# A graph attention and adjacency kernel: another order of searches and fetches, another layout of the rest slots, list sums moved and cut in pieces

## The edit

The first two searches stand ahead of `pair_keys` on VectorE. The list sums `own_sum` are a copy on ScalarE, and the addend comes from one more product with the identity on TensorE. Rest slot s goes to partition 8 (s mod 16) + s div 16 in place of partition s. `add_lists` works on quarters of 512 columns, and `own_weights` waits for each quarter. The last norm group of four tiles is two groups of two. The orders of calls on all engines differ; GpSimd's is shown in full, and from the others a part.

```diff
+        SLOT_STEP = 8
+        HP = P + SLOT_STEP * (REST - 1)
...
+        hpad = sb("hpad", [P, 4, HP], F16)
+        slot_no = sb("slot_no", [P, HP], F32)
...
-        NORMS = ((0, 4), (4, 8), (8, 12), (12, 16))
+        NORMS = ((0, 4), (4, 8), (8, 12), (12, 14), (14, 16))
...
+            pool.iota(slot_i, [[1, HP // SLOT_STEP], [P // SLOT_STEP, SLOT_STEP]], base=1, channel_multiplier=0).then_inc(iota_set, 1)
```

GpSimd's order:

```diff
             load_tile(2)
             load_tile(3)
             load_tile(4)
@@ -541,71 +546,71 @@
             load_tile(8)
             load_tile(9)
             load_tile(10)
+            load_tile(11)
+            add_first(1)
+            add_second(0)
+            load_tile(12)
+            load_tile(13)
+            add_second(1)
+            load_tile(14)
             gather_rest(0)
-            load_tile(11)
-            gather_rest(1)
-            load_tile(12)
-            gather_rest(2)
-            add_first(1)
-            load_tile(13)
             add_first(2)
-            add_second(0)
-            add_first(3)
-            gather_rest(3)
-            load_tile(14)
-            add_second(1)
             load_tile(15)
-            add_first(4)
-            add_second(2)
             list_rows(0)
             list_rows(1)
+            add_first(3)
             list_columns(0)
+            add_first(4)
+            gather_rest(1)
+            gather_rest(2)
+            add_first(5)
             list_rows(2)
+            list_rows(3)
+            add_second(2)
+            gather_rest(3)
             add_second(3)
+            list_rows(4)
+            gather_rest(4)
+            add_second(4)
             list_columns(1)
-            add_first(5)
-            add_second(4)
-            list_rows(3)
-            gather_rest(4)
+            gather_rest(5)
             list_columns(2)
-            list_rows(4)
+            list_rows(5)
             list_columns(3)
-            list_rows(5)
             list_columns(4)
-            gather_rest(5)
+            gather_rest(6)
             add_second(5)
             list_columns(5)
-            gather_rest(6)
+            add_first(6)
             edge_x()
-            add_first(6)
+            add_first(7)
             gather_rest(7)
-            add_first(7)
             add_second(6)
             add_first(8)
+            add_second(7)
+            edge_nbr_x()
+            add_first(9)
+            add_second(8)
             gather_rest(8)
-            add_second(7)
             gather_rest(9)
-            add_second(8)
-            add_first(9)
+            gather_rest(10)
             add_first(10)
             add_first(11)
+            gather_rest(11)
             add_second(9)
+            add_second(10)
+            add_second(11)
+            gather_rest(12)
             add_first(12)
-            edge_nbr_x()
-            add_second(10)
-            gather_rest(10)
             add_first(13)
-            gather_rest(11)
-            gather_rest(12)
-            add_second(11)
             add_first(14)
             add_second(12)
             gather_rest(13)
+            gather_rest(14)
+            gather_rest(15)
             add_second(13)
             add_second(14)
-            gather_rest(14)
             add_first(15)
-            gather_rest(15)
             add_second(15)
             edge_w()
```

TensorE:

```diff
@@ -644,7 +649,10 @@
                 if n >= 6:
                     pe.wait_ge(hit_set, QP)
                 for J in range(4 * g, 4 * g + 4):
-                    last = pe.matmul(bank[:, 6 + b, (J % 4) * P:(J % 4 + 1) * P], a8[:, J, blk(b)], ident16[:], start=True, stop=True)
+                    pe.matmul(bank[:, 6 + b, (J % 4) * P:(J % 4 + 1) * P], a8[:, J, blk(b)], ident16[:], start=(J == 4 * g),
+                              stop=False, skip_group_check=True)
+                last = pe.matmul(bank[:, 6 + b, :], ident16[:], a8[:, b, 4 * g * P:4 * (g + 1) * P], start=False, stop=True,
+                                 skip_group_check=True)
                 last.then_inc(own_tr, 1)
 
             def rest_places(n):
@@ -657,7 +665,7 @@
                 pe.wait_ge(hpad_set, n + 1)
                 for t in range(t0, t1):
                     for k in range(REST):
-                        at = REST - 1 - k
+                        at = SLOT_STEP * (REST - 1 - k)
                         last = pe.matmul(bank[:, 5, NT + 2 * t:NT + 2 * t + 2], hpad[:, t - t0, at:at + P],
                                          payload[:, t - t0, k, :], start=(k == 0), stop=(k == REST - 1))
                 last.then_inc(rest_mm, 1)
@@ -671,8 +679,9 @@
...
             def own_weights(n):
                 if n == 0:
-                    pe.wait_ge(lists_added, OT)
                     pe.wait_ge(r_set, 1)
+                if n % 2 == 0:
+                    pe.wait_ge(lists_added, OT * (n // 2 + 1))
                 if n >= 2:
                     pe.wait_ge(w_saved, n - 1)
...
             pe.wait_ge(consts, 1)
-            low_rows(0)
-            low_rows(1)
             column_sums(0)
             column_sums(1)
+            low_rows(0)
             own_columns(0)
+            low_rows(1)
             own_columns(1)
...
-            row_sums(5)
             live_rows()
             spread_live()
+            row_sums(6)
             turn_edges()
-            row_sums(6)
             row_sums(7)
             project_edges()
-            row_sums(8)
             own_weights(0)
             own_weights(1)
+            row_sums(8)
             own_weights(2)
             own_y(0)
+            row_sums(9)
             own_y(1)
             own_y(2)
+            row_sums(10)
+            own_weights(3)
+            own_weights(4)
             edge_scores()
-            own_weights(3)
+            row_sums(11)
             own_y(3)
-            own_weights(4)
-            row_sums(9)
-            row_sums(10)
+            own_weights(5)
+            own_y(4)
+            row_sums(12)
+            own_y(5)
             edge_sums()
-            edge_nbr_sums()
-            own_weights(5)
-            row_sums(11)
-            row_sums(12)
-            own_y(4)
             own_weights(6)
             own_weights(7)
+            edge_nbr_sums()
+            row_sums(13)
+            own_y(6)
+            row_sums(14)
+            row_sums(15)
             edge_shares()
-            own_y(5)
-            row_sums(13)
-            row_sums(14)
-            own_y(6)
             own_y(7)
             own_y(8)
             own_y(9)
-            row_sums(15)
             own_y(10)
             own_y(11)
+            own_y(12)
             patch()
-            own_y(12)
             last_y(0)
             last_y(1)
```

ScalarE and VectorE:

```diff
+            def own_sum(n):
+                b, g = n % OT, n // OT
+                act.wait_ge(own_tr, n + 1)
+                act.activation(s_list[:, b, 4 * g * P:4 * (g + 1) * P], bank[:, 6 + b, :], ACT.Copy, saturate=False).then_inc(summed, 1)
+
...
@@ -1299,8 +1324,8 @@
                 mark(dve.tensor_tensor(upto[:, ts], bank[:, 5, ts], c2[:, ts], ALU.add))
                 link(dve.tensor_scalar(place[:, ts], bank[:, 5, ts], float(REST), None, ALU.add))
                 dve.tensor_tensor(hpad[:, 0:w, :],
-                                  place[:, ts].rearrange("p (t o) -> p t o", o=1).broadcast_to((P, w, P + REST - 1)),
-                                  iota[:, 0:P + REST - 1].rearrange("p (o m) -> p o m", o=1).broadcast_to((P, w, P + REST - 1)),
+                                  place[:, ts].rearrange("p (t o) -> p t o", o=1).broadcast_to((P, w, HP)),
+                                  slot_no[:].rearrange("p (o m) -> p o m", o=1).broadcast_to((P, w, HP)),
                                   ALU.is_equal).then_inc(hpad_set, 1)
 
...
-            def own_sum(n):
-                b, g = n % OT, n // OT
-                ms = slice(4 * g * P, 4 * (g + 1) * P)
-                dve.wait_ge(own_tr, n + 1)
-                dve.tensor_tensor(s_list[:, b, ms], a8[:, b, ms], bank[:, 6 + b, :], ALU.add, saturate=False).then_inc(summed, 1)
...
-            def add_lists(b):
-                dve.wait_ge(list_scaled, b + 1)
-                second = lbuf[:, OT + b, :]
-                link(dve.scalar_tensor_tensor(second, second, l_dinv[:, S1 + b:S1 + b + 1], lbuf[:, b, :], ALU.mult, ALU.add))
-                dve.scalar_tensor_tensor(lbuf[:, b, :], s_list[:, b, :], l_dinv[:, b:b + 1], second, ALU.mult,
-                                         ALU.add).then_inc(lists_added, 1)
+            def add_lists(c):
+                dve.wait_ge(list_scaled, OT)
+                at = slice(4 * c * P, 4 * (c + 1) * P)
+                for b in range(OT):
+                    second = lbuf[:, OT + b, at]
+                    link(dve.scalar_tensor_tensor(second, second, l_dinv[:, S1 + b:S1 + b + 1], lbuf[:, b, at], ALU.mult, ALU.add))
+                    dve.scalar_tensor_tensor(lbuf[:, b, at], s_list[:, b, at], l_dinv[:, b:b + 1], second, ALU.mult,
```

(258 more changed lines are left out.)

1 line of the change is left out of this document (removed).

## The computation

```python
# x: 2048 x 512 f32; adj: 2048 x 2048 of 0 and 1, about 2 ones off the diagonal per row, and a full diagonal
x = layernorm(x + L0(x, adj, pairs, Wq, bq, Wk, bk))
x = layernorm(x + L1(x, adj, adj))

def L0(x, agg, pairs, ...):            # attention over the edges of agg
    q = (x[sub] @ Wq.T + bq).reshape(-1, 8, 64)
    k = (x[obj] @ Wk.T + bk).reshape(-1, 8, 64)        # 10000 pairs (sub, obj)
    scores = zeros(8, n, n).at[:, sub, obj].set((q * k).sum(-1) / 8)
    scores = where(1 - agg, -inf, scores); scores[:, i, i] = 1e-7
    return softmax(scores).sum(0) / 8 @ x

def L1(x, C, A):                       # called with C = A = adj
    S = (A + A.T) / 2 + I
    d = S.sum(1) ** -0.5
    return C @ (d[:, None] * S * d[None, :]) @ x
```

## The kernel as it stood

| | before |
|---|---|
| time, median of 3 runs | 221.19 us (219.49 to 222.95) |
| the profiled execution's own time | 223.69 us |
| its span, slowest core | 221.7 us |
| spans of the 8 cores | 208.1 to 221.7 us |
| busy TensorE, VectorE, ScalarE, GpSimd | 121.7, 161.1, 86.1, 94.7 us |
| moved by DMA | 31.12 MB, mean 140 GB/s |
| searches (FIND_INDEX8), 16 | 36.7 us |

### Its profile

The page is one execution under the profiler, slowest core; times in us unless marked ns, Lnnn a source line. Parts: engine busy times, 40 slices in busy tenths (PEclk is TensorE's granted clock), DMA queues, the critical chain, the costliest instruction groups (busy, mean ns, idle before and its releaser), DMA issues.

```text
span 221.7 us, 2437 instructions; the slowest of 8 cores (208.1 to 221.7 us)
## 1 busy us (share of the span) xinstructions
PE 121.7 (55%) x756; PEld 57.6 (26%) x756; DVE 161.1 (73%) x476; ACT 86.1 (39%) x101; POOL 94.7 (43%) x89
## 2 busy tenths in 40 slices
PE   0004806824090297948231508998843959999920
PEld 0002305412050152414111203244420433343400
DVE  4139999999997969996995328999830969964260
ACT  2893973622069111030690338116540414404020
POOL 7100500288481078714347606996878752100000
PEclk9999999999999999596555555999995895899985
DMA  6899999479999969995997746317799756000011
GB/s 73 70 78 86 109 89 88 116 67 127 167 158 248 318 155 237 245 258 112 247 333 212 179 165 168 83 38 132 141 241 296 160 128 173 9 0 0 3 52 53
DMA packets 15335, 31.12 MB, mean 140 GB/s; under 512 B 3878, under 2 KB 5926, under 8 KB 14358
## 3 DMA queue, kind: packets, MB, share of 16 engines
q0 software_dynamic: 9152, 21.63, 57.1%
q1 hardware_dynamic: 6164, 9.26, 12.5%
HBM read 49.27 MB, written 2.62 MB: 234 GB/s over the span
## 4 chain that ended last, share of the span: by engine, by line
DMA 34%; DVE 30%; PE 13%; issue 7%; POOL 5%; another core or an unknown queue 5%; ACT 2%; SPq 1%; POOLq 0%; DVEq 0%
DMA lbuf<-in_adj,nbr_u 12%; DVE nbr_u L1276 10%; PE bank L703 8%; DMA w_f<-in_adj_t,rest_i 6%; DMA w_f<-in_adj,rest_i 6%; DMA diag_t<-in_diag 5%; DMA v<-in_x,nbr_u 5%; DVE w_f L1410 2%; DVE lbuf L1377 2%; DVE lbuf L1378 2%; DVE stats L1388 2%; PE bank L669 2%; POOL lbuf L478 1%; DVE v L1386 1%
## 5 line engine op out<-in xcount | busy, mean ns | idle before, releaser
L1276 DVE FIND_INDEX8 nbr_u<-ones,a 128x8 uint32<-128x2056 uint8 x16 | 36.7, 2294 | 0.0
L492 POOL DMA_INDIRECT v<-in_x,nbr_u x16 | 27.3, 1703 | 17.9 <-DMA v<-in_x,nbr_u 13.1
L669 PE MATMUL bank<-gbuf,spread 128*128 128x512 f32 x32 | 23.2, 838 | 15.9 <-DMA gbuf<-in_x,rest_i 15.9
L502 POOL DMA_INDIRECT gbuf<-in_x,rest_i x16 | 19.7, 1230 | 21.7 <-DVE rest_i L1312 17.6
L703 PE MATMUL bank<-v,w_f 128*128 128x512 f32 x52 | 25.8, 637 | 1.4 <-DVE w_f L1410 1.4
L484 POOL DMA_INDIRECT v<-in_x,nbr_u x16 | 16.3, 1020 | 19.5 <-DVE nbr_u L1276 15.5
L1106 ACT ACTIVATE bank<-x,rows 128x512 f32<-128x512 f32 x16 | 11.0, 686 | 33.8 <-DVE v L1386 26.0
L627 PE MATMUL bank<-ge,key_l 20*128 20x512 f16 x20 | 10.6, 612 | 18.6 <-DVE key_r L1269 18.6
L1010 ACT ACTIVATE sgn<-bank,half_p 128x500 fp8e4<-128x500 f32 x20 | 12.6, 675 | 19.3 <-PE bank L627 10.7
L1317 DVE TENSOR_SCALAR spread<-iota,rest_f 128x128 f32<-128x128 f32 x16 | 4.8, 299 | 15.1 <-remote 9.3
L478 POOL DMA_INDIRECT lbuf<-in_adj_t,nbr_u x4 | 6.5, 1631 | 19.0 <-DMA lbuf<-in_adj,nbr_u 18.7
(11 more groups left out here) (309 smaller groups left out, 272.7 us busy)
## 6 DMA issues: line engine op xcount, KB each, us to landing
a<-in_adj POOLq DMA_DIRECT2D x16, 256.0 KB, 11.9
x<-in_x SPq DMA_DIRECT2D x8, 512.0 KB, 18.1
w_rows<-w_f SPq DMA_DIRECT2D x8, 256.0 KB
a<-in_wq_t SPq DMA_DIRECT2D x1, 1024.0 KB
a<-in_wk_t SPq DMA_DIRECT2D x1, 1024.0 KB
v<-in_x,nbr_u POOLq DMA_INDIRECT x32
out_dram<-x_own SPq DMA_DIRECT2D x2, 256.0 KB, 2.6
gbuf<-in_x,rest_i POOLq DMA_INDIRECT x16, 4.6
```

The costliest lines, as they stand in the source:

```text
L492: pool.indirect_dma_start(v32[:, t, :], None, x_pad, bass.IndirectOffsetOnAxis(ap=u32(nbr_u[:, t, 1:2]), axis=0), bounds_check=N - 1, oob_ ...
L502: pool.indirect_dma_start(gbuf[:, t % NG, :], None, x_pad, bass.IndirectOffsetOnAxis(ap=u32(rest_i[:, t:t + 1]), axis=0), bounds_check=N - ...
L669: pe.matmul(bank[:, 2 + t % 2, :], spread[:, t % 4, :], gbuf[:, t % NG, :], start=False, stop=True, skip_group_check=True).then_inc(s_mm, 1)
L1276: dve.max_index(nbr_u[:, J, :], ones8[:], a8[:, J, :].bitcast(U8)).then_inc(found, 1)
```

## Forecast, written ahead of the run

No single limit: VectorE searches to 75 us, row fetches to 130 us, TensorE at the end. 221.2 - 5 (searches) - 6 (spread slots) + 1 (new orders) = 211 us, list pieces counted as nothing; range 203 to 219.

## On the chip

Faster: a run takes 4.1% less time than it did.

| | before | after |
|---|---|---|
| time, median of the runs | 221.72 us (219.49 to 222.95, 4 runs) | 212.04 us (211.35 to 217.78, 4 runs) |
| ratio after / before | | 0.9585, 95% interval 0.9483 to 0.9688 |
| time of the profiled execution | 223.69 us | 211.83 us |
| its span, slowest core | 221.7 us (core 3) | 209.9 us (core 7) |
| spans of the 8 cores | 208.1 to 221.7 us | 199.1 to 209.9 us |

The kernel is faster by 4.1% (3.1 to 5.2%), 9 to 10 us. In some executions one die or one core runs slower, whatever the kernel; these are in the medians but in no ratio, and the trace of the ninth experiment is of one, of which only landings, one start and TensorE's clock are used.

The account below looks back on a forecast made before the run.

Parts of the forecast that it names:

- 6 us of gain from the spread rest slots: Two successive rest fetches on the chain, 13.16 and 13.78 us, fall to 10.6 us or somewhat less each: 6 us.
- 1 us of loss from all the new orders: Allowance in the sum for the changed orders of calls: 1 us added to the forecast time.
- The first two searches ahead of the pair keys save 5 us: Two searches of about 2.5 us fit in VectorE's wait until 14.6 us, so searches end some 5 us earlier.
- The lists in pieces bring TensorE's own weights up to 7 us forward, and none of it reaches the end: TensorE needs only a quarter of the list adding before beginning: up to 7 us earlier there, counted for nothing.
- From 182 us on TensorE's work is unchanged and fills the time, so only an earlier start of it counts: Last stage: TensorE busy 26.47 of 27 us from 182 to 209 us; only head start reaching it counts.
- postponed gathers then starve TensorE: Part of the no-gain case: earlier starts only queue fetches, late gathers hold TensorE, about 222 us; within 2% given 0.14.
- Total traffic bounds the fetches (the case for no gain): DMA engines already busy 0.78 from 100 to 130 us; unchanged traffic binds, about 222 us; within 2% given 0.14.

Follow-up runs that it names:

- the ninth experiment: Rest slots on every fourth partition in place of every eighth, in the kernel before with two searches ahead of the pair keys and spread slots: 214.24 us, ratio 0.9659.

## Afterwards

### Why the prediction was right in the total and wrong in its terms

The forecast was 211 us, and 212.04 us was measured: 4.1% faster (interval 3.1 to 5.2%). The total is right by luck: two wrong terms cancel, 6 us of gain from the spread rest slots, which did not come, and 1 us of loss from all the new orders, one of which brought 6.5 us.

**The main cause is the new order of GpSimd's fetches**, which the forecast priced, together with all other orders, as a loss of 1 us. With searches ahead and spread slots but all orders old, the kernel took 219.46 us; with GpSimd's new order added, and nothing else, 212.92 us, as fast as the whole change (ratios to before 0.9823 and 0.9612, the whole change 0.9585). The other way round, the whole change with GpSimd's old order took 227.08 us, slower than before (ratio 1.0257). What happens can be read in TensorE's waits: with the old order it stands still in the middle of the last stage (from the first `own_weights` to the last product) for the rest rows of tile 10, 9.5 us on the slowest core of the kernel with searches ahead and spread slots, 6.6 us in the kernel before. GpSimd issues that fetch at 160.5 us, behind other fetches, such as those of the first neighbours of tiles 11 and 12, that are needed later; with its new order it issues it at 145.7 us, and that wait is gone. The new order has a price: a wait of 4.7 us on the slowest core, for the rest rows of tile 8, now stands ahead of the first own weights, which start 6.7 us later (medians over the cores). The stage behind them went from 62.2 to 52.0 us at about the same TensorE work of 50 us, so the last product ends 3.8 us earlier on the median core and 7.1 us earlier on the slowest one. The whole list counts, not one call: with that fetch alone moved ahead, a wait of 7.7 us for the next fetch took its place, and the kernel took 216.12 us. Which other calls of the list matter was not taken apart further.

Point by point:

- *The first two searches ahead of the pair keys save 5 us.* Right in mechanism, somewhat too large: alone they gave 3.6 us (ratio 0.9836). What VectorE waits for until 14.6 us is by name the transfer of `in_diag`, which the keys need with the pairs; that changes nothing in the sum. The gain lies on the slower cores, where the last search started at 73 to 74 us and now starts at 67 to 70 us. In the changed kernel most of the 5 us head start is lost again in waits for loads of adjacency rows: GpSimd waits 16 us for a fetch of neighbours (15.9 to 16.3 us on the eight cores) ahead of the load of tile 14, and putting the keys first again moved the last search by only 1 us there.
- *Spread rest slots save 6 us.* This is the step that failed. In the changed kernel packed slots took 210.59 us, no slower; in the kernel before, searches ahead took 217.76 us without and 219.46 us with the spreading (ratios 0.9836 and 0.9823). The two fetches of whole matrix rows by the rest slots, which were to fall from 13.2 and 13.8 us to 10.6 us or less, landed after 12.4 and 12.7 us there. The weakness was that one pair of lists on one core was compared. The columns in the page of the kernel before show no difference (the last number is the median in us from issue to landing):

```profile
lbuf<-in_adj_t,nbr_u POOLq DMA_INDIRECT x4, 13.0
w_f<-in_adj_t,rest_i POOLq DMA_INDIRECT x2, 12.9
```

Over the cores the rest lists of before took 12.5 and 12.9 us and the neighbour lists 11.1 and 11.0 us, not 14.3 against 10.6 us. The idea behind the step, that packed rows fall to few DMA engines, is borne out in part, but a step of eight does not cure it: with slots on every fourth partition the same fetches landed after 11.4 and 11.0 us and the kernel took 214.24 us (ratio 0.9659, interval 0.9572 to 0.9746; apart from packed slots, 0.9786 to 0.9886, and overlapping a little with every eighth partition, 0.9703 to 0.9943). The Trainium skill, page DMA: Bandwidth & Descriptors, section The descriptor swizzle, says for a transfer to 128 partitions that a DMA engine serves four neighbouring partitions and the four that lie 32 further on. Worked out from that page's rule, 64 filled slots, a round number taken for the sum, are an estimated 8 rows on each of 8 engines when packed, again 8 rows on each of 8 engines (every second one) at a step of eight, and 4 rows on all 16 at a step of four. The landings agree in their order, 26 us for the pair packed, 25 us at eight, 22 us at four, but fall by far less than half. They also depend on what else runs: in the changed kernel the pair took 30 us packed and 27 to 29 us at eight, and at eight with GpSimd's old order 22 us. The records here do not show which engine moved which row, so the assignment itself is not shown.
- *The lists in pieces bring TensorE's own weights up to 7 us forward, and none of it reaches the end.* Right for the time. With whole lists the first own weights started 6.4 us later, and the kernel took 213.2 us (ratio 0.9524), no slower. On the median core 2.7 of the 6.4 us were still there at the last product; the time does not show them.
- *From 182 us on TensorE's work is unchanged and fills the time, so only an earlier start of it counts.* This reading hid the main cause. TensorE was full from 182 to 209 us after it had stood still from 163 to 170 us, for a fetch, with the rest of its list behind it. The view of its waits over the whole last stage has the 6.6 us in one line:

```profile
PE bank L669 <- DMA gbuf<-in_x,rest_i: 6.6, 1, 6.6
```

The forecast named "postponed gathers then starve TensorE" as a risk of the change, but not that they already did so before it.

- *Total traffic bounds the fetches (the case for no gain).* It did not hold for the kernel's time: with GpSimd's order swapped alone, the same bytes took 6.5 us less in one kernel and 15 us more in another. It holds for moments. While TensorE stood still for tile 10 the DMA engines were busy 0.97 to 1.00 of the time, and the late fetch took 9.3 us from issue to the end of the wait; that is why its place in the list counts.

What the new orders of TensorE, VectorE and ScalarE, the list sums on ScalarE and the split norm group bring beyond GpSimd's order cannot be told from zero here (0.9585 against 0.9612, both intervals about one per cent each way). With GpSimd's old order they cost 7.6 us (227.08 against 219.46 us).

### What to carry to other kernels

When one engine issues all fetches, one after another, and another engine uses them in its own fixed order, compare the two lists position by position: a fetch that is late in one and early in the other stops everything behind it, and an engine that looks full at the end may only be working off what that stop left behind. Look for the longest single wait of the engine that ends the kernel, over the whole stage and not only at its end. A fetch whose rows are spread to use more DMA engines has to be checked by its time from issue to landing, on several cores, against a second step of the spreading.

### What was not expected of the hardware

- The step of the rest slots matters where "spread" alone hardly does. In the kernel with the searches ahead, the two fetches by rest slots landed after 12.3 and 13.6 us packed, 12.4 and 12.7 us on every eighth partition (12.3 and 13.6 us once more with one rest fetch moved), and 11.4 and 11.0 us on every fourth, while the fetches by neighbours, whose layout is the same in all, took 10.7 to 11.9 us throughout (medians over the cores that show them).
- Before, cores 1, 3, 5 and 7 had spans of 214.9 to 221.7 us and cores 0, 2, 4 and 6 of 208.1 to 211.6 us. With the two searches ahead of the keys and nothing else changed all eight lay between 209.6 and 215.8 us. The transfer that the keys wait for landed at 12.6 to 13.7 us on the even cores and at 14.6 to 15.4 us on the odd ones; the last search then started at 68.6 to 70.6 us on the even and at 72.9 to 74.4 us on the odd cores, so the difference grew on the way.
- TensorE's granted clock over the last stage was 0.97 (0.965 to 0.975) in the five kernels with GpSimd's new order and 0.92 to 0.94 in the six with the old one, one of these with a single call moved (medians over the cores), at about the same work. On the slowest core of the kernel before it was 1.00 up to the wait for tile 10, 0.50 in the 3 us of full work right behind it and 0.92 in the next 3 us (and 0.64 to 0.67 once more from 182 to 192 us, without such a wait ahead of it); with searches ahead, spread slots and GpSimd's new order it was 1.00 from 150 us to the end on the slowest core. The shorter stage is thus the wait and a little clock.
